# Expert layers: the routing mask moved from a matrix product into a VectorE pass over the up product

### Which function is being tuned?

```python
scores = sigmoid(xf @ gate_w.T + lb_bias)
topw, topi = top_k(scores, 2)
topw = topw / (topw.sum(-1, keepdims=True) + 1e-08)
for e in range(8):
    m = topi == e
    sel = m.any(axis=-1)
    wmean = (topw * m).sum() / maximum(m.sum(), 1)
    y = (silu(xf @ expert_gate_w[e].T) * (xf @ expert_up_w[e].T)) @ expert_down_w[e].T
    out = out + where(sel[:, None], y * wmean, 0)
out = out + (silu(x @ shared_gate_w.T) * (x @ shared_up_w.T)) @ shared_down_w.T
```

### What does the change do?

- The pick product and the operand `pick` are gone. VectorE instead multiplies the up product in PSUM by the mask (`mask` holds chosen minus one; the pass adds 1.0 and multiplies), in an extra pass for each expert unit ahead of `hid`.
- All choices are transposed in four groups of 16 chunks (three at the start of the stage, the fourth behind the first down products) in place of four transposes for each tile. They are stored in DRAM, and for each tile two DMAs repeat an expert's row over its 64 partitions into `mask`, which has two buffers.
- GpSimd makes the low part `hid_lo` of every unit; before, VectorE made it for all but the first two.
- TensorE issues gate and up of unit n+3 behind the down products of unit n, and ScalarE's silu runs one unit further ahead.

```diff
+        selT = sb("selT", [P, GROUPS, P], BF16)
+        choices = nc.dram_tensor("choices", [GROUPS, E, GROUP, P], BF16)
...
+        mask = sb("mask", [P, 2, UNITS - 1, 512], BF16)
...
+            def store_choices(lo, hi):
+
+                sp.wait_ge(s["selT_done"], 1 if lo == 0 else 2)
+                for g in range(lo, hi):
+                    sp.dma_start(choices[g].rearrange("e n p -> n e p"), selT[:, g, :]).then_inc(choice_stored, 16)
+
+            def spread_mask(tile):
+
+                g, t = divmod(tile, GROUP // 4)
+                if tile >= 2:
+                    sp.wait_ge(s["mask_done"], SH * (tile - 1))
+                for a in range(2):
+                    chosen = choices[g].rearrange("(u a) n p -> a u (n p)", a=2)[a:a + 1, :, t * 512:(t + 1) * 512]
+                    load(mask[a * I:(a + 1) * I, tile % 2, :, :], chosen.to_broadcast([I, SH, 512]),
+                         mask_loaded[tile % 2])
+
+            store_choices(0, GROUPS - 1)
+            sp.wait_ge(choice_stored, 16 * (GROUPS - 1))
+            spread_mask(0)
+            spread_mask(1)
...
-            for n in range(2):
+            def hidden_lo(n, j):
                 pool.wait_ge(s["hi_done"], n + 1)
-                nc.gpsimd.tensor_tensor(hid_lo[:, n, :], hid[:, n, :], hid_hi[:, n, :].bitcast(F32),
+                wait_count(pool, "down_done", n - 1)
+                nc.gpsimd.tensor_tensor(hid_lo[:, j % 2, :], hid[:, j % 2, :], hid_hi[:, j % 2, :].bitcast(F32),
                                         ALU.subtract).then_inc(s["lo_done"], 1)
...
-                last = three(ps_g[j % 2][:], gw_hi[:, u, :], gw_lo[:, u, :], x_hi, x_lo, True, u == UNITS - 1)
-                if u < UNITS - 1:
-
-                    pe.wait_ge(s["selT_done"], tile + 1)
-                    last = mm(ps_g[j % 2][:], pick[:, u].rearrange("e a i -> e (a i)"), selT[:, t, :],
-                              start=False, stop=True, skip_group_check=True)
-                last.then_inc(s["g_done"], 1)
+                three(ps_g[j % 2][:], gw_hi[:, u, :], gw_lo[:, u, :], x_hi, x_lo, True, True)\
+                    .then_inc(s["g_done"], 1)
...
-            choice(0, 0)
+            choices_T(0, 0, GROUPS - 1)
             gate_up(0, 0, 0)
-            choice(1, 1)
             gate_up(1, 1, 0)
+            gate_up(2, 2, 0)
...
-                    if i < UPR - 2:
-                        gate_up(n + 2, i + 2, b)
+                    if first_row and i == 0:
+                        choices_T(1, GROUPS - 1, GROUPS)
+                    if first_row and i == 1:
+
+                        pe.wait_ge(s["router"], ROUTER_OPS)
+                        pe.wait_ge(s["selT_done"], 2)
+                        mm(ps_m[:, 0:2 * E], ones_f[:], tot[:], start=True, stop=True).then_inc(s["tot_ps"], 1)
+                    if i < UPR - 3:
+                        gate_up(n + 3, i + 3, b)
                     elif not last_row:
-                        gate_up(n + 2, i + 2 - UPR, b + 1)
...
+                        gate_up(n + 3, i + 3 - UPR, b + 1)
...
                     hidden_hi(n, i)
-                    if not (first_row and i == 0) and (i < UPR - 1 or not last_row):
-                        silu(n + 1, i + 1)
+                    if first_row and i == 0:
+                        choices_T(1, GROUPS - 1, GROUPS)
+                    if i < UPR - 2 or not last_row:
+                        silu(n + 2, i + 2)
...
+            def masked_up(b, i):
+
+                t, u = unit(i)
+                if u == SH:
+                    return
+                n = b * UPR + i
+                dve.wait_ge(s["u_done"], n + 1)
+                if u == 0:
+                    dve.wait_ge(mask_loaded[t], (b + 1) * 32)
+                V.scalar_tensor_tensor(out=ps_u[i % 2][:], in0=mask[:, t, u, :], scalar=1.0, in1=ps_u[i % 2][:],
+                                       op0=ALU.add, op1=ALU.mult).then_inc(s["mask_done"], 1)
+                dve.wait_ge(s["mask_done"], b * (2 * SH) + i - 1)
...
-            def hidden_lo(n, j):
-
-                dve.wait_ge(s["hi_done"], n + 1)
-                wait_count(dve, "down_done", n - 1)
-                wait_count(dve, "lo_done", n)
-                V.tensor_tensor(hid_lo[:, j % 2, :], hid[:, j % 2, :], hid_hi[:, j % 2, :].bitcast(F32),
-                                ALU.subtract).then_inc(s["lo_done"], 1)
-
...
+                    masked_up(b, i)
                     hidden(n, i)
...
-                    hidden_lo(n, i)
```

More of the change, by code:

```diff
@@ L22 @@
 UNITS = 5
-MASKED_OUT = -1.0e30
 LN_EPS = 1e-5
@@ L44, in adaln_block @@
     TILES = B * 2
+    GROUP = P // E
+    GROUPS = NCH // GROUP
     with ExitStack() as ctx:
@@ L74, in adaln_block @@
         ones_f = sb("ones_f", [P, P])
-        pick = sb("pick", [P, UNITS - 1, 2, I], BF16)
         order = sb("order", [P, E])
@@ L79, in adaln_block @@
         lo_w = sb("lo_w", [P, CPB, P], F32R)
-        sel_w = sb("sel_w", [P, 2, 4, P], BF16)
+        selT = sb("selT", [P, GROUPS, P], BF16)
+        choices = nc.dram_tensor("choices", [GROUPS, E, GROUP, P], BF16)
         setup = ctx.enter_context(ExitStack())
@@ L164, in adaln_block @@
         attention.close()
-        selT = sb("selT", [P, 2, 512], BF16)
+        mask = sb("mask", [P, 2, UNITS - 1, 512], BF16)
         wmean = sb("wmean", [P, 3, E])
@@ L202, in adaln_block @@
             mod1_done mod2_done xn2_done xn2T_ps h2T_w_done h2T_done h2w_free logits_ps logits_done
-            gbT_ps gb_done logits_exp router selw_done selT_ps selT_done tot_ps wm_done dwhi_done dwlo_done
-            g_done u_done silu_done hid_done hi_done lo_done down_done osb_done gbrow_done back_done fin_done""".split()
+            gbT_ps gb_done logits_exp router sel_done selT_ps selT_done tot_ps wm_done dwhi_done dwlo_done
+            g_done u_done silu_done mask_done hid_done hi_done lo_done down_done osb_done gbrow_done back_done fin_done""".split()
         s = {n: sem(n) for n in names}
         gabo_moved = sem("gabo_moved")
+        choice_stored = sem("choice_stored")
+        mask_loaded = [sem("mask_loaded0"), sem("mask_loaded1")]
         h2_stored = [sem("h2_stored0"), sem("h2_stored1")]
@@ L232, in adaln_block @@
         CHOICE_OPS = 14
-        ROUTER_OPS = 2 * CHOICE_OPS + 9
+        ROUTER_OPS = 2 * (CHOICE_OPS - 1) + 9
         def raw_w(part, u):
@@ L335, in _, with store_out @@
             store_h2(B - 1)
[L338 to L343, removed]
+            def store_out(tile):
+                sp.wait_ge(s["fin_done"], tile + 1)
+                sp.dma_start(out_rows[tile // 2, tile % 2],
+                             x_all[:, ts(tile, 512)].rearrange("p (c d) -> p c d", d=D)).then_inc(out_stored, 16)
+            def store_choices(lo, hi):
[14 more added lines that the diff above has]
+            spread_mask(1)
+            store_choices(GROUPS - 1, GROUPS)
+            sp.wait_ge(choice_stored, 16 * GROUPS)
+            for b in range(B):
+                if b > 0:
+                    store_out(2 * b - 1)
+                if b < B - 1:
+                    spread_mask(2 * b + 2)
+                store_out(2 * b)
+                if b < B - 1:
+                    spread_mask(2 * b + 3)
+            store_out(TILES - 1)
             for half in range(2):
@@ L434, in _ @@
             step(0, 2)
-            made(nc.gpsimd.memset(pick[:], -MASKED_OUT))
-            made(nc.gpsimd.affine_select(out=pick[:], in_=pick[:], compare_op=ALU.is_equal, fill=0.0,
-                                         base=0, pattern=[[2, UNITS - 1], [1, 2], [0, I]], channel_multiplier=-1))
             made(nc.gpsimd.iota(order[:], pattern=[[-1, E]], base=E, channel_multiplier=0,
@@ L460, in _ @@
                                             ALU.subtract).then_inc(s["wlo_done"], 1)
-            for n in range(2):
+            def hidden_lo(n, j):
                 pool.wait_ge(s["hi_done"], n + 1)
-                nc.gpsimd.tensor_tensor(hid_lo[:, n, :], hid[:, n, :], hid_hi[:, n, :].bitcast(F32),
+                wait_count(pool, "down_done", n - 1)
+                nc.gpsimd.tensor_tensor(hid_lo[:, j % 2, :], hid[:, j % 2, :], hid_hi[:, j % 2, :].bitcast(F32),
                                         ALU.subtract).then_inc(s["lo_done"], 1)
+            for i in range(UPR):
+                hidden_lo(i, i)
+            with pool.Fori(1, B) as b:
+                for i in range(UPR):
+                    hidden_lo(b * UPR + i, i)
         @block.tensor
@@ L691, in back, with choices_T @@
                 last.then_inc(s["back_done"], 1)
[L693 to L698, removed]
+            def choices_T(part, lo, hi):
+                pe.wait_ge(s["sel_done"], part + 1)
+                for g in range(lo, hi):
+                    last = nc.tensor.transpose(ps_m[:].bitcast(BF16)[:, ts(g, P)],
+                                               sel_m1[:, ts(g, P)], ident_b[:])
                 last.then_inc(s["selT_ps"], 1)
-            choice(0, 0)
```

(41 more changed lines are left out.)

### What does the profiler show before the change?

How to read it: one execution, slowest core, us unless ns; L and a number is a source line. 1 busy time by engine, 2 the same in 40 slices (tenths; PEclk the granted TensorE clock), 3 DMA queues, 4 the chain that set the end, 5 groups by cost and what they waited for, 6 DMA issues and landing times.

```text
span 527.2 us, 10242 instructions
## 1 busy us (share of the span) xinstructions
PE 492.3 (93%) x2511; PEld 365.6 (69%) x2527; DVE 432.5 (82%) x1110; ACT 333.9 (63%) x932; POOL 245.8 (47%) x354
## 2 busy tenths in 40 slices
PE   3899999999999999999999738799999999999996
PEld 2567777777777777777777525577777777777773
DVE  6599999999999999999999978566656666666664
ACT  2246777777777777777777464465655565665653
POOL 3677888787888888888878561000000000000000
PEclk9999999999999999999999968799999999999999
DMA  4093001110111011101111011000001010000001
GB/s 131 0 231 86 21 23 40 42 42 0 42 41 42 1 42 41 41 5 38 42 40 42 2 40 40 1 21 22 20 20 35 4 40 20 20 20 20 20 21 40
DMA packets 25059, 18.96 MB, mean 36 GB/s; under 512 B 2459, under 2 KB 20790, under 8 KB 25014
## 3 DMA queue, kind: packets, MB, share of 16 engines
q1 hardware_dynamic: 25014, 18.44, 11.1%
HBM read 5.85 MB, written 4.19 MB: 19 GB/s over the span
## 4 chain that ended last, share of the span: by engine, by line
POOL 40%; PE 38%; issue 16%; DVE 2%; ACT 1%; DMA 1%; POOLq 1%; SPq 0%; DVEq 0%
POOL kv L394 23%; POOL rstd L375 6%; POOL lo_w L414 5%; PE ps_q L649 2%; PE ps_i L649 2%; PE ps_s L679 2%; PE ps_t L649 2%; PE ps_c L679 2%; PE ps_q L650 2%; PE ps_t L650 2%; PE ps_q L651 2%; PE ps_a L649 2%; PE ps_t L651 2%; PE ps_s L682 2%; PE ps_a L650 2%
## 5 line engine op out<-in xcount | busy, mean ns | idle before, releaser
L531 PE MATMUL ps_c<-kv,tri 128*128 128x384 f32 (+1 forms) x384 | 128.8, 456 | 0.0
L394 POOL TENSOR_TENSOR kv<-qk,v_aug 128x1024 f32<-128x1024 f32 x64 | 126.2, 1972 | 1.3 <-DVE qk L984 1.3
L992 DVE TENSOR_TENSOR prod<-ps_c,qk 128x384 f32<-128x384 f32 x192 | 98.5, 540 | 0.3 <-PE ps_c L534 0.3
L1232 DVE TENSOR_TENSOR hid_lo<-hid,hid_hi 128x512 fp32r<-128x512 f32 x78 | 54.0, 693 | 44.6 <-ACT hid_hi L896 43.5
L531 PEld LDWEIGHTS ps_c<-kv,tri 128*128 128x128 f32 x384 | 64.4, 193 | 30.5 <-issue 12.0
L1035 DVE TENSOR_REDUCE red<-prod 128x144 f32<-128x1152 f32 x64 | 85.0, 1328 | 0.0
L896 ACT ACTIVATE hid_hi<-hid 128x512 fp32r<-128x512 f32 x80 | 50.5, 632 | 47.9 <-DVE hid L1218 44.7
L492 PE MATMUL ps_a<-w_qkv,hT 128*128 128x384 f32 x128 | 53.8, 503 | 0.0
L776 ACT ACTIVATE xn<-x_all,nmr,rstd 128x128 f32<-128x128 f32 x64 | 31.6, 493 | 21.3 <-POOL nmr L380 21.3
L787 ACT ACTIVATE v_aug<-ps_a 128x128 f32<-128x128 f32 x64 | 24.9, 390 | 28.9 <-PE ps_a L492 28.7
L1218 DVE TENSOR_TENSOR hid<-silu_g,ps_i 128x512 f32<-128x512 f32 x40 | 27.5, 688 | 17.5 <-PE ps_i L651 16.7
(11 more groups left out here) (221 smaller groups left out, 1280.4 us busy)
## 6 DMA issues: line engine op xcount, KB each, us to landing
x_all<-in_L_attn_x_dram SPq DMA_DIRECT2D x8, 512.0 KB, 5.8
h_hi<-hi_w SPq DMA_DIRECT2D x16, 256.0 KB, 2.3
h_lo<-lo_w SPq DMA_DIRECT2D x16, 256.0 KB, 2.4
out_dram<-x_all SPq DMA_DIRECT2D x16, 256.0 KB, 2.3
wmod_sb<-in_L_wmod_dram SPq DMA_DIRECT2D x1, 384.0 KB
gl<-L_ffn_expert_gate_w_dram SPq DMA_DIRECT2D x4, 64.0 KB, 4.0
gl<-n_L_ffn_expert_up_w_dram SPq DMA_DIRECT2D x4, 64.0 KB, 3.2
room<-L_ffn_expert_down_w_dram SPq DMA_DIRECT2D x4, 64.0 KB, 2.0
```

Source lines behind the costliest of these rows:

```text
L394: nc.gpsimd.tensor_tensor(kv[:, c2 % 2, :].rearrange("p (m h d) -> p m h d", h=HEADS, m=HD), k_b.broadcast_to(shape), v_b.broadcast_to(shape),
L531: last = mm(ps_c[k][:, 0:w], tri[:], kv[:, c3 % 2, k * BANKW:k * BANKW + w], start=True, stop=True)
L992: V.tensor_tensor(prod[:, cols].rearrange("p (m x) -> p m x", x=P), ps_c[k][:, 0:BANKW].rearrange("p (m x) -> p m x", x=P), qk[:, c3 % 4, ...
L1232: V.tensor_tensor(hid_lo[:, j % 2, :], hid[:, j % 2, :], hid_hi[:, j % 2, :].bitcast(F32), ALU.subtract).then_inc(s["lo_done"], 1)
```

### How fast was the old version?

| | before |
|---|---|
| median of 3 runs | 527.77 us (527.51 to 529.08) |
| profiled execution | 529.05 us, span 527.2 us |
| TensorE busy | 492.3 us (93%) |
| VectorE busy | 432.5 us (82%) |
| ScalarE busy | 333.9 us (63%) |
| GpSimd busy | 245.8 us (47%) |
| from 400 to 420 us: TensorE, VectorE, ScalarE, GpSimd busy | 20.00, 12.46, 12.74, 0.00 us |
| granted TensorE clock, 400 to 420 us | 1.00 |

### What did the forecast say?

TensorE was taken to bound the expert stage before and after. Pick products (14.7 us) and transposes (4.4 us) would take 19.1 us off the path, start and end cancelling, giving 508.5 us, range 505 to 514.

### Faster or slower?

New time over old: 0.9646, so faster.

| | before | after |
|---|---|---|
| median | 528.29 us (527.51 to 529.08, 4 runs) | 509.53 us (508.86 to 510.38, 4 runs) |
| ratio | | 0.9646, 95% interval 0.9623 to 0.9668 |
| profiled execution, span | 529.05 us, 527.2 us | 509.59 us, 507.9 us |

The kernel became 3.5% faster, 18.8 us by the medians; 508.5 us were forecast, within 505 to 514. First the page of the kernel after: engines, then groups of the expert stage (count, busy us, mean ns, idle before), then the mask transfers (count, KB, us to landing).

What follows compares the result with a forecast made beforehand.

Steps and rivals of the forecast that it cites:

- What sets the pace: Expert stage: TensorE issues a 512-column product every 0.23 us without gaps; 64 pick products removed give 14.7 us.
- The transposes of choices: TensorE, expert stage: one of 16 groups of transposes stays, so 15 x 0.29 = 4.4 us go.
- No other engine becomes the limit: Per expert unit: TensorE 2.1 us, VectorE 1.4, ScalarE 1.2, GpSimd 1.29, so TensorE still sets the pace.
- The longer path just fits: One unit's path grows to 4.3 us, against 4.6 us of 20 products with three units of lookahead.
- The masks load in time: Expert stage: the masks have about seven units, 14 us, to be loaded again.
- Start and end cancel: Expert stage: one more gate and up unit moves into waiting time at the start; the longer path shows once at the end.
- The way to the other side: VectorE and GpSimd slow each other; VectorE needs some 2.5 us a unit, about 533 us; slower: 0.04.

### Why was the prediction right?

- **What sets the pace.** I took it that TensorE, with a new 512-column product every 0.23 us, sets the pace of the expert stage before and after. It does, and the products taken from it are the main cause of the measured gain: with its 64 pick products alone left out the kernel before took 513.66 us, 14.7 us less than its 528.38 us (forecast for them: 14.7), with the transposes in the rows left out as well it took 510.33 us, and the kernel after takes 509.53 us. A product of zeros put into each expert unit of the kernel after brought 14.2 us back (523.75 us). Relief of VectorE is not the cause: leaving out the picks alone gave 14.7 us with VectorE's work unchanged. Nor is the clock: in the rows it was granted in full (1.00) before and after.
- **The transposes of choices.** I put 15 groups at 0.29 us, 4.4 us. In the trace a group costs 0.29 to 0.31 us; left out on top of the picks, 14 groups gave about 3.4 us by the ratios (0.9723 and 0.9658), with intervals of about 0.002 on either side. The size fits within that. Part of what is missing shows in the trace: with picks and transposes gone and two units of lookahead kept, the weight loads waited 12 times, 3.3 us in total, for the low part, and a row of ten units took 21.94 us against 21.72 us in the kernel after. So some 1.5 us of the gain (0.2 us in each of seven rows) need the new schedule too.
- **No other engine becomes the limit.** Between 400 and 420 us after, TensorE was busy 20.0 us, VectorE 12.2, ScalarE 12.3, GpSimd 11.3. The mask pass took the 0.69 us that hid takes, as I had assumed.
- **The longer path just fits.** I put 4.3 us for the path of one unit, from its last up product to its low part, against 4.6 us of other products. In the trace after, the path from the start of the last up product to the end of the low part took 4.31 us, and TensorE came to the product that needs it after 4.88 us: twenty products lie between, as I had counted, and the up product itself comes on top. The room is smaller than these two numbers say, as the weight load waits for the low part and starts 0.23 us earlier; once in most rows it waited 0.17 to 0.19 us, at next to no cost. That the third unit of lookahead is needed was shown by taking it back: 549.76 us, with the product of the low part waiting for GpSimd. And with the low part made by VectorE instead the kernel took 542.02 us, 2.71 us an expert unit on VectorE. Both would have been slower than the kernel before.
- **The masks load in time.** A mask transfer landed after 5.7 us (median), against seven units of 2.08 us, some 14 us, and no wait for one shows in the trace.
- **Start and end cancel.** I took one more unit of gate and up done early, at the start, to pay for the longer path, which shows once at the end. This was a rough guess, and that it held as a sum is partly luck: the kernel before without the products (ratio 0.9658) and the kernel after (0.9646) agree within their intervals, but the parts were others. Without the mask pass the kernel takes 507.14 us, and its trace is 1.4 us shorter from the stage's first product on: 0.2 us at the start, 0.4 us spread over the rows, for which no wait shows, and 0.7 us at the end, where nothing is left to hide the pass. Against that stand the 1.5 us in the rows that the new schedule saves. The span also holds about 0.7 us ahead of the stage, which are spread between executions and not the change: the stage's first gate product began between 315.61 and 316.43 us in the eight traces, 0.7 us earlier also in a run whose attention stage was untouched.
- **The way to the other side didn't come.** I had feared that VectorE and GpSimd, busy side by side, would slow VectorE's two passes of a unit to 1.0 or 1.1 us each. In the rows they did not slow each other: low part 1293 ns against 1285, hid 687 against 688. The slowdown does exist in this kernel, but with other operands. At the start of the stage the router's operations on VectorE run beside the first two low parts (timelines of VectorE and GpSimd, kernel after):

```profile
324.44 1.43 POOL L496 TENSOR_TENSOR hid_lo<-hid,hid_hi 128x512 fp32r<-128x512 f32 x1 [2.02 <-ACT hid_hi L929]
...
324.78 1.65 DVE L1225 TENSOR_TENSOR gl<-gl 128x512 f32<-128x512 f32 x1
```

The addition on VectorE, two operands in SBUF, took 1.65 us beside GpSimd's pass and ends 0.56 us behind it; in the kernel before it ran alone and took 0.69 us:

```profile
326.25 0.69 DVE L1193 TENSOR_TENSOR gl<-gl 128x512 f32<-128x512 f32 x1
```

hid and the mask pass read one operand from PSUM, and beside the same GpSimd operation they kept their 0.69 us. By the Trainium skill, "SBUF — State Buffer", section "SBUF: two separate sides", VectorE and GpSimd share one pair of SBUF ports, held for a whole instruction, and VectorE takes it when it runs in a two-port mode or, against a GpSimd operation that reads SBUF, when it has two inputs in SBUF. The trace agrees: beside the GpSimd operation 1.65 us with two SBUF inputs, 0.69 us with one.

### What carries over to other kernels?

Where one engine issues without gaps, price what is taken from it by the distance between starts, and then ask of everything added elsewhere only two things: does each engine stay under the new period (2.1 us here), and does the longest path of one unit still fit into the lookahead. Taking products away shortens the time that the lookahead covers as well: with the products gone and two units of lookahead kept, 0.2 us a row went to new waits. Both questions have sharp edges: here about 0.3 us were to spare in most units and nothing in one unit of a row, and one unit of lookahead less, or the low part left on VectorE, turned a gain of 18.8 us into a loss of 14 to 21 us. Before work is put on GpSimd beside VectorE, see whether VectorE's operations have two inputs in SBUF.

### What did the hardware show beyond that?

- Two operations of VectorE that don't depend on each other started 0.61 us apart though each is recorded with 0.69 us (low part, then mask pass, where VectorE makes the low part); where the kernel makes the second wait for what the first wrote, it was 0.72 us (mask pass, then hid). A sum of durations is then too long by 0.08 us or too short by 0.03 us an operation. My forecast of 548 to 560 us for the low part on VectorE had 0.73 us for the first distance, 0.12 us too much in each of 64 units: some 8 us, more than the 6 us by which the measured 542.02 us lies below it. The Trainium skill, "Perfetto Trace Analysis", section "Optimizing Scalar/DVE Operations", says that the write acknowledgement, counted in a profiled latency, overlaps with the next instruction; the 0.61 us against 0.69 agree.
- A pick or zero product and the up product behind it are recorded 0.04 us apart, the one after that 0.42 us later. Only the distance over the pair, 0.46 us, tells the cost; read singly, the pick would have looked free.
